# The second projection in two passes, with v2 as two more columns, and 16 of 32 v2 sums in the last head

### Which function is being tuned?

```python
def _gat_layer(x, src, dst, W, a_src, a_dst, bias, concat):
    h = (x @ W).reshape(N, H, C)                 # layer 2: [1250,2048] @ [2048,768]
    al_s = jnp.einsum('nhc,hc->nh', h, a_src)
    al_d = jnp.einsum('nhc,hc->nh', h, a_dst)
    e = jax.nn.leaky_relu(al_s[src] + al_d[dst], NEG_SLOPE)
    m = jax.ops.segment_max(e, dst, num_segments=N)
    ex = jnp.exp(e - m[dst])
    ...                                          # softmax over the edges of each dst
    out = jax.ops.segment_sum(msg, dst, num_segments=N)
h = jax.nn.elu(_gat_layer(layernorm(x), ..., W1, ..., concat=True))   # 4 heads of 512
x = x + _gat_layer(h, ..., W2, ..., concat=False)                     # 1 head of 768
x = x + ffn(layernorm(x))
```

### What does the change do?

The v2 columns move beside W2's own (a tile of D + 4 columns with v2's hi and lo halves in front), so the second projection itself yields the logits: its first pass makes 2 + 320 columns of all ten tiles, its second the other 448. Each pass uses every tile: eight slots in place of four hold them, and twelve loads in place of ten fill them. `al2`, `al2_columns` and the selector are gone. The maxima, the shifts and P of layer 2 are made in the second pass and behind it. Six sums for v2 in place of 14 stand beside head 1's projection, and 16 in place of eight in the last head.

```diff
+    W2S = [at(o_h + W2B * i, [128, 2, D + 4], F16) for i in range(6)]
+    W2S += [at(o_w2s + W2B * i, [128, 2, D + 4], F16) for i in range(9)]
+    HT += [at(o_p + 8000 * i, [128, 2, NCH, T], F16) for i in range(5)]
...
+        HALF_A = list(range(NT))
+        HALF_B = [9, 2, 3, 4, 5, 6, 7, 8, 0, 1]
+        HT_SLOT = [0, 1, 3, 4, 5, 6, 7, 2, 1, 0, 2, 1]
...
-        V2_H1 = [2, 2, 2, 2, 1, 1, 1, 1, 1, 1]
-        V2_LATE = {3: [0, 2, 2, 2, 2] + [0] * 10}
-        V2_FIRST = 3 * CH
+        V2_H1 = [1] * 6 + [0] * 4
+        V2_LATE = {3: [0, 2, 2, 2, 2, 2, 2, 2, 1, 1] + [0] * 5}
+        V2_FIRST = 2 * CH
...
-        P2_STEPS = [0, 0, 0, 0, 6, 6, 6, 6, 6, 2]
+        P2_STEPS = [0] * (NT + 4) + [5, 5, 5, 5, 5, 0, 7]
...
+        DA = 320
...
             def p_hi(h, b, i):
                 act.wait_ge(s_p4, q + 1)
+                if h == H and b == 0:
+                    act.wait_ge(s_pj2, NT + 2 + min(4, (4 * N * i + 4 * N - 1) // 8000))
...
             def w2_lo(ch):
                 dve.wait_ge(s_w2h, ch + 1)
+                if ch in (0, V2_FIRST):
+                    dve.wait_ge(s_vs, 1 if ch == 0 else 2)
+                V.tensor_copy(W2S[ch][:, :, 0:2], V2S[:, ch, :, :])
...
-            h2_lo(0)
-            for j in range(NT):
-                chain_max(H, j)
+            for u in range(NT):
+                h2_lo(u)
+            chain_row(H)
+            for u in range(NT, NT + 3):
+                h2_lo(u)
+                for j in range((0, 4, 8)[u - NT], (4, 8, NT)[u - NT]):
+                    chain_max(H, j)
             chain_shift(H)
-            h2_lo(1)
             chain_shift_rows(H)
-            for j in range(2, NT):
-                p_steps(H, P2_STEPS[j])
-                h2_lo(j)
+            h2_lo(NT + 3)
+            for u in range(NT + 4, 2 * NT):
+                p_steps(H, P2_STEPS[u])
+                h2_lo(u)
+            p_steps(H, P2_STEPS[2 * NT])
...
-                    if c == CH - 1 and NB * h + b:
-                        al2(NB * h + b - 1)
...
-            for j in range(NT):
+            for u in range(2 * NT):
+                q = u // NT
...
+                part = w2_part(q)
                 for ch in range(NCH):
-                    if j == 0:
+                    if u == 0:
                         pe.wait_ge(s_w2l, ch + 1)
-                        if ch == 12:
-                            al2(NB * H - 1)
-                    if j == 1:
-                        if ch == 2:
-                            al2_columns()
-                        if ch == 6:
-                            chain_row(H)
-                    for q in range(2):
-                        ins = mm3(PS[0:T, b + q, 0:DH], lambda a: ht[:, a, ch, :],
-                                  lambda r: W2S[ch][:, r, DH * q:DH * q + DH], ch == 0, ch == NCH - 1)
+                    if u == NT and ch == 4:
+                        chain_row(H)
+                    if u == NT + 3 and ch == 8:
+                        chain_shift(H)
+                    ins = mm3(PS[0:T, b, 0:part.stop - part.start], lambda a: ht[:, a, ch, :],
+                              lambda r: W2S[ch][:, r, part], ch == 0, ch == NCH - 1)
                 ins.then_inc(s_pj2, 1)
```

More of the change, by code:

```diff
@@ L146, in build @@
     VJL = at(o_w2s + 6144, [128, D], F32)
[L147 to L162, removed]
+    WVL = [at(o_w2s + off, [128, D], F32) for off in (9216, 12288, 25536)]
+    W2B = 3104
+    ROW3 = at(o_w2s + 5 * W2B, [T, 2, N], F32)
+    assert o_w2s + 25536 + 3072 <= o_y and 5 * W2B + 8 * N <= 25536
+    W2S = [at(o_h + W2B * i, [128, 2, D + 4], F16) for i in range(6)]
+    W2S += [at(o_w2s + W2B * i, [128, 2, D + 4], F16) for i in range(9)]
+    assert o_w2s + 9 * W2B <= o_y and W2B >= 4 * (D + 4)
+    W2S.append(at(o_a + 1920, [128, 2, D + 4], F16))
+    HT = [at(o, [128, 2, NCH, T], F16) for o in (o_t, o_h1, o_h1 + 8000)]
+    HT += [at(o_p + 8000 * i, [128, 2, NCH, T], F16) for i in range(5)]
+    H2 = [at(o_h + 6 * W2B + 3104 * i, [T, 2, D + 2], F16) for i in range(7)]
+    assert o_h + 6 * W2B + 3104 * 7 <= o_e
+    H2.append(at(o_a - 2016, [T, 2, D + 2], F16))
+    H2 += [at(o_w2s + 30720 + 3104 * i, [T, 2, D + 2], F16) for i in range(2)]
+    assert o_w2s + 30720 >= o_y and o_w2s + 30720 + 6208 <= min(o_y + 8032, 183040) and 3104 - 2016 <= 1920
     X2 = at(o_w2s, [T, NT, D], F32)
-    B2R = at(o_w2s + 30720, [T, D], F32)
+    B2R = at(o_h1, [T, D], F32)
     X2T = at(o_e, [128, 2, KD, N], F16)
@@ L213, in build @@
     V2F = small([128, NCH, 2], F32)
-    V2S = small([128, NCH, 20], F16)
-    SEL = small([12, NB, 2], F32)
+    V2S = small([128, NCH, 2, 2], F16)
     AL = small([T, 2, H + 1, NT], F32)
@@ L357, in build @@
         s_h1s = [sem(f"h1_stored{b}") for b in range(2)]
-        s_a2 = sem("al2_part_done")
-        s_a2r = sem("al2_rows_kept_then_scaled")
-        s_a2c = sem("al2_columns_done")
+        s_a2r = sem("al2_of_tile_scaled")
         s_vs = sem("v2_split")
@@ L428, in step, with half_tile, ht_use @@
             return NT * (NB * h + b) + i
-        def ht_use(j):
-            return (HT[0], s_ht[0], 16) if j == 0 else (HT[1 + (j - 1) % 3], s_ht[1 + (j - 1) % 3], 16 * (1 + (j - 1) // 3))
+        HALF_A = list(range(NT))
+        HALF_B = [9, 2, 3, 4, 5, 6, 7, 8, 0, 1]
+        HT_SLOT = [0, 1, 3, 4, 5, 6, 7, 2, 1, 0, 2, 1]
+        def half_tile(u):
+            return (HALF_A + HALF_B)[u]
+        def ht_use(u):
+            v = half_tile(u) if u < NT or half_tile(u) >= 2 else NT + half_tile(u)
+            return HT[HT_SLOT[v]], s_ht[v % 4], 16 * (v // 4 + 1)
         def v2_in(ch):
@@ L451, in shift_row, with bank2, w2_part, h2_cols @@
             return ROW3 if h == H - 1 else ROW
-        def bank2(j):
-            return (0, 2, 6)[j % 3]
+        def bank2(u):
+            return (6, 7, 0, 1, 2, 3)[u % 6]
+        def w2_part(q):
+            return slice(0, DA + 2) if q == 0 else slice(DA + 2, D + 2)
+        def h2_cols(q):
+            return slice(0, DA) if q == 0 else slice(DA, D)
+        def h2_place(u):
+            return PS[0:T, bank2(u), 2:DA + 2] if u < NT else PS[0:T, bank2(u), 0:D - DA]
+        def h2_made(u):
+            return 3 * (u + 1) if u < NT else 3 * NT + u + 1 - NT
         def mask_use(h, j):
@@ L644, in _ @@
                     sp.dma_start(MSKD[j, r], MSK[r, j % 2, :]).then_inc(s_ms[j % 2], 16)
-                if j % 2:
+                if j % 2 and j < 6:
                     load_v2(5 + j // 2)
@@ L700, in _, with load_ht @@
                 else:
+                    store_h1(NB * h - 1)
+                    for ch in range(V2_FIRST + 3, NCH - 1):
+                        load_v2_late(ch)
+                    store_h1(NB * h)
                     load_v2_late(NCH - 1)
-                    store_h1(NB * h - 1)
                     for ch in range(3, 5):
                         load_w2(ch)
-                    store_h1(NB * h)
                     for ch in range(5, 8):
                         load_w2(ch)
-            def load_ht(j):
-                place, arrived, value = ht_use(j)
-                if j == 0:
+            def load_ht(v):
+                if v == 0:
                     sp.wait_ge(s_h1s[(NB * H - 3) % 2], 32 * ((NB * H - 3) // 2 + 1))
@@ L715, in load_ht @@
                     sp.wait_ge(s_p6, NT * NB * H)
-                elif j == 1:
-                    sp.wait_ge(s_a2, NB * H - 1)
+                elif v == 1:
                     sp.wait_ge(s_h1s[(NB * H - 2) % 2], 32 * ((NB * H - 2) // 2 + 1))
-                elif j == 2:
-                    sp.wait_ge(s_a2, NB * H)
+                elif v == 2:
+                    sp.wait_ge(s_att, NG * H)
+                elif v == 6:
                     sp.wait_ge(s_h1s[(NB * H - 1) % 2], 32 * ((NB * H - 1) // 2 + 1))
[L722 to L725, removed]
+                elif v >= 8:
+                    sp.wait_ge(s_pj2, (2, 1, NT + 7, NT + 8)[v - 8])
+                if v >= 4:
+                    sp.wait_ge(s_ht[v % 4], 16 * (v // 4))
+                sp.dma_start(HT[HT_SLOT[v]][:, :, :, :].rearrange("p a c n -> p (a c n)"),
+                             H1D[v % NT].rearrange("p a c n -> p (a c n)")).then_inc(s_ht[v % 4], 16)
+            load_w2(8)
             load_ht(0)
-            for ch in range(8, 11):
+            for ch in range(9, 11):
                 load_w2(ch)
@@ L735, in _ @@
                 load_w2(ch)
+            load_ht(2)
             store_h1(NB * H - 1)
[L737 to L740, removed]
+            for v in range(3, NT):
+                load_ht(v)
+                if v == 7:
+                    sp.wait_ge(s_w2l, NCH)
+                    for t in range(2):
+                        load_masks(H, t)
             chain_row(H)
-            load_ht(3)
             for t in range(2, 5):
                 load_masks(H, t)
-            load_ht(4)
             chain_shift(H)
-            for j in range(5, NT):
-                load_ht(j)
-            sp.wait_ge(s_pj2, NT)
```

(89 more changed lines are left out.)

4 lines of the change are left out of this document (removed).

### What did one profiled run look like?

The page is one execution under the profiler, slowest core; times in us unless marked ns, Lnnn a source line. Parts: engine busy times, 40 slices in busy tenths (PEclk is TensorE's granted clock), DMA queues, the critical chain, the costliest instruction groups (busy, mean ns, idle before and its releaser), DMA issues.

```text
span 1321.1 us, 18384 instructions
## 1 busy us (share of the span) xinstructions
PE 1207.5 (91%) x7111; PEld 802.9 (61%) x7111; DVE 873.4 (66%) x1766; ACT 609.4 (46%) x1108; POOL 161.9 (12%) x144
## 2 busy tenths in 40 slices
PE   4887778888999799999999999999998799999996
PEld 3665443444555455545788888888556566666664
DVE  7889879988997899898543652444786323333330
ACT  5679356476546554876403650102311144444441
POOL 1000000000000000000000004000103734333322
PEclk9998999988999899999999999998999899999999
DMA  8344530462145323412753206213201587677532
GB/s 185 125 143 145 147 97 20 122 164 81 44 129 158 89 57 102 124 36 78 267 158 103 78 15 178 70 41 102 72 1 47 160 225 180 171 177 181 162 63 32
DMA packets 70210, 149.66 MB, mean 113 GB/s; under 512 B 10629, under 2 KB 34693, under 8 KB 69498
## 3 DMA queue, kind: packets, MB, share of 16 engines
q1 hardware_dynamic: 63467, 131.23, 33.2%
q0 software_dynamic: 6656, 17.26, 6.8%
HBM read 115.88 MB, written 34.59 MB: 114 GB/s over the span
## 4 chain that ended last, share of the span: by engine, by line
PE 58%; DVE 21%; issue 6%; ACT 6%; DMA 4%; SPq 2%; POOL 2%; POOLq 0%; DVEq 0%; ACTq 0%
PE PS L1775 47%; PE PS L1918 6%; DVE sb L1421 3%; DVE sb L1400 3%; DVE sb L1436 2%; DVE sb L1429 2%; SPq L541 2%; DVE sb L1288 1%; DVE sb L1470 1%; DVE sb L1371 1%; DVE sb L1481 1%; DMA sb<-aa_d 1%; POOL sb L850 1%; DMA sb<-in_L_ffn_w_dram 1%; DVE sb L1317 1%
## 5 line engine op out<-in xcount | busy, mean ns | idle before, releaser
L1775 PE MATMUL PS<-sb,sb 128*125 128x384 f16 (+8 forms) x4404 | 780.5, 337 | 45.3 <-DVE sb L1293 27.0
L1775 PEld LDWEIGHTS PS<-sb,sb 128*125 128x125 f16 (+3 forms) x4404 | 541.0, 128 | 269.0 <-issue 55.6
L1918 PE MATMUL PS<-sb,sb 125*128 125x375 f16 (+1 forms) x1440 | 263.1, 343 | 0.0
L1918 PEld LDWEIGHTS PS<-sb,sb 125*128 125x128 f16 x1440 | 140.5, 98 | 119.7 <-issue 9.5
L1619 DVE SCALAR_TENSOR_TENSOR sb<-sb,sb 128x2304 f16<-128x2304 f32 x27 | 68.8, 2557 | 84.5 <-ACT sb L1143 84.5
L1016 ACT ACTIVATE sb<-sb 125x375 f32<-125x375 f32 (+1 forms) x150 | 81.4, 543 | 83.6 <-DVE sb L1421 83.2
L830 POOL TENSOR_TENSOR sb<-sb,sb 125x768 f32<-125x768 f32 x10 | 18.0, 1838 | 803.2 <-DMA sb<-in_x_dram 803.2
L1421 DVE SCALAR_TENSOR_TENSOR sb<-sb,sb,sb 125x375 f32<-125x375 f32 (+1 forms) x150 | 95.6, 638 | 5.6 <-ACT sb L1010 5.4
L1010 ACT ACTIVATE sb<-sb,sb 125x375 f32<-125x375 f32 (+1 forms) x150 | 93.7, 628 | 0.7 <-DMA sb<-aa_d 0.7
L1429 DVE SCALAR_TENSOR_TENSOR sb<-sb,sb 125x375 f32<-125x375 f32 (+1 forms) x150 | 87.7, 585 | 1.2 <-ACT sb L1016 1.1
L1436 DVE TENSOR_TENSOR sb<-sb,sb 125x375 f16<-125x375 f32 (+1 forms) x150 | 87.9, 586 | 0.1
(11 more groups left out here) (188 smaller groups left out, 1062.0 us busy)
## 6 DMA issues: line engine op xcount, KB each, us to landing
sb<-in_L_ffn_w_dram SPq DMA_DIRECT2D x24, 1152.0 KB, 5.7
sb<-in_L_gnn_W_dram SPq DMA_DIRECT2D x32, 384.0 KB, 4.6
sb<-xt_d SPq DMA_DIRECT2D x30, 375.0 KB, 4.9
sb<-mask_d SPq DMA_DIRECT2D x20, 546.9 KB
sb<-h_d SPq DMA_DIRECT2D x10, 1000.0 KB, 5.4
h_d<-sb SPq DMA_DIRECT2D x16, 375.0 KB, 4.8
sb<-aa_d SPq DMA_DIRECT2D x5, 1093.8 KB
h_d<-sb SPq DMA_DIRECT2D x8, 500.0 KB, 5.0
```

The lines of the kernel that those rows point to most:

```text
L1775: ins = M(out_, lhs(a), rhs(b), start=first and a + b == 0, stop=last and a == 1)
L1918: ins = M(PS[:, t, 0:n], hb[:, i, pa, 128 * c:128 * c + 128], P[:, i, pb, lo:lo + n], start=i == 0 and pa + pb == 0, stop=i == NT - 1 and ...
```

### How fast was the old version?

| | |
|---|---|
| median of 3 runs | 1326.48 us (1324.44 to 1327.47) |
| profiled execution's own time | 1322.85 us |
| its span | 1321.1 us |
| TensorE busy | 1207.5 us (91%) |
| VectorE busy | 873.4 us (66%) |
| ScalarE busy | 609.4 us (46%) |
| chain that ended last | PE 58%, DVE 21%, issue 6%, ACT 6%, DMA 4% |
| matmuls of the second projection | 960 of 384 columns (L1775) |
| TensorE idle until VectorE's h_lo (L1293) | 27.0 us in 8 waits |

### What was expected?

TensorE was taken to bound the kernel where the change acts, with VectorE close behind. The terms -4 - 7 - 5 + 4 + 1.5 = -10.5 us took 1326.5 to 1316 us, with 1305 to 1325 in 8 of 10 cases.

### Did it help?

New time over old: 1.0074, so slower.

The changed kernel takes 1336.03 us (median of 20 runs, 1327.36 to 1342.87) against 1324.99 us before (20 runs, 1320.10 to 1330.36): 1.0074 times as long, 95% interval 1.0058 to 1.0090. The profiled execution took 1339.11 us, its span is 1337.4 us.

A forecast was written before the change was run, and what follows sets the result against it.

The forecast's parts named there:

- The small matmuls with v2 in heads 0 to 2: TensorE in heads 0 to 2: of 14 us of removed small matmuls half, 7 us, was counted as gain.
- those in head 3: TensorE in the last head: the 3.6 us of removed small matmuls were counted as no gain, VectorE being full at its start.
- The share of busy time in windows (90 to 100%): Sign used for the heads: TensorE, busy in nearly every window, was taken to bound the kernel, with VectorE close behind.
- The price of 1.8 us a group: In the heads: each group of eight small v2 matmuls was worth about 1.8 us, only where VectorE doesn't limit.
- the 4 us of small matmuls there: Second projection: one group of eight and the column matmuls go, counted in full as 4 us, as nothing else limits there.
- Two passes in place of one: Second projection: passes of 322 and 448 columns cost next to nothing, 770 columns in place of 768 per chunk.
- The eight sums for v2 moved into the last head: VectorE: eight sums of 952 ns, 7.6 us, give back 5 us in head 0's period and cost 4 us in the last head.
- The sixteen small copies beside W2 and the seams: Copies, W2's last chunk, late shift rows and seven P steps behind the second pass together cost about 1.5 us.
- The way to the other side: Last head VectorE-bound by all 7.6 us, P steps delaying second attention 10 us more: 1331 us; slower by over 0.2%: 0.09.

### Why was the prediction wrong?

The forecast was 1316 us, 10.5 us faster; the kernel became 11.0 us slower (1324.99 to 1336.03, ratio 1.0074). The main cause is two seams at which the new order makes TensorE wait for VectorE. At the first, between the heads and the second projection, the short first pass asks for the splits of W2 sooner than they are made. At the second, behind the second pass, the steps of P left there run beside GpSimd's adds of x and the bias, which slow them down. The two are 14.9 us: holding GpSimd's adds back until P was made took 6.7 us off (1336.0 to 1329.3), and leaving out three of W2's 16 chunks, loads and splits, beside that took 8.2 us more (to 1321.1). Against them stood little gain, as in heads 0 to 2 TensorE was held back by VectorE and the time freed there turned into waiting.

- *The small matmuls with v2 in heads 0 to 2 are worth half of their time, 7 us, and those in head 3 nothing.* This step failed. The kernel before with 15.7 us of them left out was only 3.0 us faster, and in its trace the 12.9 us of them left out in heads 0 to 2 gave 0.2 us and the 2.9 us left out in head 3 gave 1.7, the other way round than forecast. Where the projection for head 3 goes on, the wait for the lower part of h, which VectorE makes, is 7.59 us with them and 12.09 in the changed kernel, and the end of that wait is at 442.0 us both times. The small matmuls filled idle time of TensorE that the profile couldn't show while they ran. The share of busy time in windows (90 to 100%) was read as a limit; the wait at the end of the head, 7.6 us for VectorE, was the sign that a head is paced by VectorE with ScalarE. The price of 1.8 us a group was also a little high: the twelve groups take 19.1 us, 1.6 each, and by their times in the trace 12.9 us of them stand in heads 0 to 2 and 4.8 in head 3, not 14 and 3.6.
- *In the second projection nothing else limits, so the 4 us of small matmuls there come back in full.* The matmuls did go, but the projection grew from 162.2 us (641.3 to 803.5) to 166.5 us (643.5 to 810.0). With three chunks of W2 fewer to load and split it took 158.9 us, so about 3 of the 4 us were there to be had, and the first seam took more. That nothing waited there was true of an order that asks for a chunk of W2 each microsecond. The first pass asks for one each 0.41 us, while VectorE is still in the last head, and TensorE waited 6.0 us for them in four times.
- *Two passes in place of one cost next to nothing by their widths.* Right: a tile takes 6.56 + 9.09 = 15.65 us against 15.60, and TensorE never waited for a stored tile there.
- *The eight sums for v2 moved into the last head give 5 us back beside head 1's projection and cost 4 there.* Right in kind; the two sizes lean the other way. In the traces moving them gives about 3 us back and costs 5 to 7 up to the end of the waits for W2. With them put back alone the kernel took 1336.1 us, no different.
- *The sixteen small copies beside W2 and the seams (W2's last chunk, seven steps of P left behind the second pass) cost 1.5 us.* This step failed too, and it is the term that turned the sign. It named both seams and priced them at a tenth of the 14.9 us that they measured. At the first it didn't ask how fast the first pass wants its chunks. At the second it left no room for slower steps of P, whose operations usually take 0.54 to 0.60 us. The last six took 2.15 us each (4.23 us for two), because GpSimd's adds of x and bias, which in the kernel before began while VectorE idled for 8.0 us, now ran beside them. P ended at 829.3 us, and with the adds held back at 819.4.
- *The way to the other side* was told as 1331 us: the last head held by VectorE, and P late for the second attention. It named the right places. P was late not for the attention, which went through its first two tiles without waiting, but for the x2 of the first tile: VectorE makes x2 only behind the steps of P.

The rule of the Trainium skill that bears on the second seam is in "SBUF — State Buffer", section "Who interferes with whom": a VectorE instruction with two inputs in SBUF contends with a GpSimd instruction that reads SBUF, and the pair of ports that the two engines share is an exclusive lock. The trace agrees: the P operations with two SBUF inputs went from 0.54 to 2.15 us, a little under the sum of one add of GpSimd (1.84 us, from 18.37 us for ten) and themselves, 2.38. The operations from 829.32 us on, which read at most one tile in SBUF beside PSUM, kept their 0.15 and 0.62 us beside the same adds.

Three things stay open. The runs of the changed kernel spread over 15 us (1327.4 to 1342.9) where the kernel before spreads over 10. With the adds held back ten runs spread over 8 to 10 us, and with the sums alone put back over 13, which points to the second seam but doesn't show it. How much of the loss is the lower clock by itself no run isolated; in the traces it follows idle time, and the matmuls run at it cost 3.3 us behind the first seam (with the adds held back) and 2.9 behind the second (in the changed kernel). And leaving out three chunks of W2 took away their loads (ScalarE waited 0.54 us for one) and ScalarE's part of the splits along with VectorE's, so the 8.2 us price the seam and not VectorE's splits alone. The last head itself got no shorter by it (203.8 and 203.9 us).

### What carries over to other kernels?

Before counting freed time of one engine, look at the next place where it meets the others: if it waits there already (7.6 us here), the freed time only lengthens that wait. A new order of the same work changes how fast its inputs are asked for, so set the new rate (a chunk each 0.41 us) beside the times at which the old trace shows each input ready. And work moved behind a seam runs beside whatever was already there: read which instructions of VectorE and GpSimd overlap, not only how long each takes alone.

### What did the runs show of the hardware?

- VectorE beside GpSimd: an operation on 125x375 with two SBUF inputs took 0.54 us alone and 2.15 us while GpSimd added 125x768 f32 tiles. The normalisation of x2, 125x768 from SBUF to SBUF, was hit too: 0.68 us alone and 1.88 us beside the adds (2.19 us with the adds held back, as they then ran beside all of it).
- Matmuls of 322, 384 and 448 columns back to back came 136.7, 162.5 and 189.4 ns apart (6.56 us over 48, 15.60 over 96, 9.09 over 48). "TensorE: Matmul & The Clock Gate" of the Trainium skill, section "Wait — 56ns, not 53.3ns?", states a start-to-start time of the columns divided by 2.4 GHz plus about 2.5 ns at the higher clock, and the trace agrees: that gives 136.7, 162.5 and 189.2 ns. At 322 columns too the matmuls stood this close, so their weight loads cost nothing.
- After 5.45 us of idling TensorE needed 12.13 us for 60 matmuls that otherwise took 9.98 us, so a wait of 5.5 us cost 2.2 us more than itself. The granted clock was 0.85 from 820 to 840 us, and 1.00 in the kernel with the adds held back, which had no such wait.
